# Eight extra 128x128x256 products ahead of each output product in the second attention of a ViT tower

### What is the reference?

```python
def _L1_attn_ref(h_t, ...):
    D_MODEL, N_HEADS, D_K, D_C, D_HR = (256, 8, 128, 32, 32)
    c_q = h_t @ W_DQ + b_DQ
    c_kv = h_t @ W_DKV + b_DKV
    q_c = (c_q @ W_UQ + b_UQ) ...; k_c = (c_kv @ W_UK + b_UK) ...; v_c = (c_kv @ W_UV + b_UV) ...
    q_r = (c_q @ W_QR + b_QR) ...
    k_r = (h_t @ W_KR + b_KR) ...
    attn = softmax(einsum(q, k) * scale)
    o = einsum('bhst,bhtd->bhsd', attn, v_c)
    return o @ W_O + b_O

h = _layernorm(h + _L0_attn_ref(h, ...))
h = _layernorm(h + _L0_ffn_ref(h, ...))
h = _layernorm(h + _L1_attn_ref(h, ...))
h = _layernorm(h + _L1_ffn_ref(h, ...))
```

### What was edited?

Between the waits of the output product and the product itself, eight more matmuls are issued in each step. Their left operand is 128 columns of `n_hl`, their right operand a 256-column piece of it, both resident in SBUF; they write to the upper half of `psO`, which nothing reads after the setup. No wait or signal is added.

```diff
 MIN_TILES = 3
+WARM = 8
...
             def output(st):
                 p, b, _, _ = st.item(6)
                 pe.wait_ge(S("ctx_high"), 2 * p + 2)
                 pe.wait_ge(S("ctx_low"), 2 * p + 2)
                 wait(pe, S("r"), p)
+                for n in range(WARM):
+                    nc.tensor.matmul(psO[:, D:2 * D], n_hl[:, 0, 0, 0:128], n_hl[:, n % 2, n // 2 % DC], start=True, stop=True)
                 products(psO[:, 0:D], lambda a, c: ctx_hl[:, a, c], lambda a, c: n_hl[:, a, c], DC).then_inc(S("projected"), 1)
```

### What does the profiler show before the change?

The page is one execution under the profiler, slowest core; times in us unless marked ns, Lnnn a source line. Parts: engine busy times, 40 slices in busy tenths (PEclk is TensorE's granted clock), DMA queues, the critical chain, the costliest instruction groups (busy, mean ns, idle before and its releaser), DMA issues. The chain is left out here.

```text
span 1481.5 us, 48639 instructions
## 1 busy us (share of the span) xinstructions
PE 1058.7 (71%) x16920; PEld 928.0 (63%) x16921; DVE 931.2 (63%) x3187; ACT 721.0 (49%) x2035; POOL 672.1 (45%) x978
## 2 busy tenths in 40 slices
PE   4888888755577776777774688888565787888880
PEld 3777776645466666666663577777455676777780
DVE  4988888839544444444453677777486565655763
ACT  3766667636322332333331566666355564554541
POOL 5877777606344444444443233333153343333442
PEclk9998899855699999999997555555555899989995
DMA  3011111040332332334421000000233543332224
GB/s 104 27 35 34 38 33 32 18 163 25 102 55 46 64 86 57 81 62 101 131 44 29 18 22 24 21 21 20 76 132 86 134 113 84 94 88 43 40 43 139
DMA packets 62748, 94.93 MB, mean 64 GB/s; under 512 B 10526, under 2 KB 47232, under 8 KB 62016
## 3 DMA queue, kind: packets, MB, share of 16 engines
q1 hardware_dynamic: 41872, 65.55, 14.1%
q0 software_dynamic: 20784, 28.19, 11.3%
HBM read 72.15 MB, written 26.94 MB: 67 GB/s over the span
## 5 line engine op out<-in xcount | busy, mean ns | idle before, releaser
L1051 PE MATMUL e_psH<-e_xt_hl,e_w_hl 128*128 128x128 f16 x4992 | 314.2, 223 | 38.5 <-DVE e_xt_hl L1189 30.4
L1051 PEld LDWEIGHTS e_psH<-e_xt_hl,e_w_hl 128*128 128x128 f16 x4992 | 297.5, 100 | 55.7 <-DVE e_hidden L1223 38.1
L1132 POOL DMA_INDIRECT sum<-e_y,e_y_rows x109 | 182.0, 1670 | 325.1 <-DVE e_y_rows L1185 307.3
L1022 PE MATMUL e_psY<-e_w_hl,e_hid_hl 128*128 128x256 f16 x1740 | 232.8, 288 | 7.0 <-DVE e_hid_hl L1200 6.5
L1022 PEld LDWEIGHTS e_psY<-e_w_hl,e_hid_hl 128*128 128x128 f16 x1740 | 176.7, 103 | 36.5 <-DVE e_hid_hl L1200 10.8
L1032 PE MATMUL e_psX<-routing_eye,e_x 128*128 128x128 f32 x212 | 48.3, 311 | 152.9 <-DMA e_x<-x,e_idx 152.9
L1077 ACT ACTIVATE e_xt_hl<-e_psX 128x256 f16<-128x256 f32 x106 | 40.7, 384 | 225.9 <-PE e_psX L1032 225.9
L1140 POOL DMA_INDIRECT e_x<-x,e_idx x104 | 109.6, 1054 | 87.6 <-POOL e_idx L1138 85.9
L1200 DVE TENSOR_TENSOR e_hid_hl<-e_hidden,e_hid_hl 128x256 f16<-128x256 f32 x290 | 117.3, 422 | 42.5 <-ACT e_hid_hl L1092 38.1
L1107 ACT ACTIVATE e_hidden<-e_psH,e_b 128x128 f32<-128x128 f32 x328 | 101.9, 363 | 80.5 <-PE e_psH L1051 79.3
L1174 DVE TENSOR_SCALAR e_y<-e_psY,e_slot_w 128x256 f32<-128x256 f32 x63 | 30.5, 484 | 165.2 <-DMA sum<-e_y,e_y_rows 163.8
(11 more groups left out here) (269 smaller groups left out, 2534.3 us busy)
## 6 DMA issues: line engine op xcount, KB each, us to landing
plan_w_stage<-experts SPq DMA_DIRECT2D x56, 256.0 KB, 4.3
plan_w_stage<-experts SPq DMA_DIRECT2D x32, 384.0 KB
a_x_in<-patches SPq DMA_DIRECT2D x32, 216.0 KB, 5.0
sum<-x SPq DMA_DIRECT2D x2, 2496.0 KB
x<-a_h SPq DMA_DIRECT2D x128, 37.0 KB
r_x<-x SPq DMA_DIRECT2D x6, 640.0 KB, 5.9
a_x<-sum SPq DMA_DIRECT2D x64, 37.0 KB
plan_w_stage<-experts SPq DMA_DIRECT2D x1, 2048.0 KB
```

The costliest lines, as they stand in the source:

```text
L1022: ins = nc.tensor.matmul(psY[:], hid_hl[:, a, m], down_w(b, z, m), start=m == 0 and (a, z) == (0, 0), stop=m == HC - 1 and a == 1)
L1051: ins = nc.tensor.matmul(psH[k % NB][:, z, mm], up_w(b, a, z, c, 2 * k + mm), xt_hl[:, r, c], start=i == 0, stop=i == 3 * DC - 1)
L1132: nc.gpsimd.indirect_dma_start(out=acc_rows, out_offset=bass.IndirectOffsetOnAxis(ap=y_rows[:, 0:1], axis=0), in_=y[:], in_offset=None, co ...
```

### What were the times without the change?

| | |
|---|---|
| median time of the kernel | 1480.33 us |
| span of the profiled execution | 1481.5 us |
| busy over the span: PE (TensorE matmul) | 1058.7 us, 71% |
| DVE (VectorE) | 931.2 us, 63% |
| ACT (ScalarE) | 721.0 us, 49% |
| POOL (GpSimd) | 672.1 us, 45% |
| output products of the second attention, first to last start | 845.3 to 1056.0 us |

### Did it help?

New time over old: 1.0128, so slower.

The changed kernel takes 1495.18 us (median of 4 runs, 1489.0 to 1505.41) against 1481.03 us (median of 4 runs of the kernel before, 1475.03 to 1482.7). The ratio is 1.0128, with a 95% interval of 1.0076 to 1.018: the change makes it slower, by 11 to 27 us. The medians alone lie 14.15 us apart, in the lower part of that interval.

What follows compares the result with a forecast made beforehand. VectorE, ScalarE and their hand-offs were taken to make the second attention's 6.6 us step; 0 to 0.2 us a step back, 0 to 6 us in all, less a few us while the clock is down, gave 1478 us, range 1460 to 1507 us.

Steps and rivals of the forecast that it cites:

- That TensorE does not set the pace, and that a faster TensorE brings little: Second attention: VectorE hardly ever waits for TensorE's products, so a faster TensorE gives back only 0 to 0.2 us a step.
- That the clock would be granted for most of the stage: Second attention: eight wide products raise TensorE's clock from 0.50 to full for most of the stage; its step falls to 3.6 us.
- That the delay costs nothing once the clock is up: Ahead of the output product: eight products take 0.83 us a step at full clock, 1.65 at half; TensorE stays within VectorE's step.
- The strongest way to the slower side: Second attention: clock at half, TensorE's step 7.2 us against 6.6; about 1500 us, up to 1519; slower by over 0.5%: 0.32.

### Why was the prediction wrong?

The main cause: the eight products stand in TensorE's queue ahead of the output product and the turn, run mostly at half clock, and so hold both up by more than VectorE and ScalarE have to spare, about 1.66 us in a step in which all of them do; nothing that the higher clock gives elsewhere reaches the path. The kernel went from 1481.03 us to 1495.18 us, ratio 1.0128, where 1478 us was forecast. With the same eight products moved to the start of the step, where TensorE was idle, it took 1480.07 us, ratio 0.999 (0.9959 to 1.0022), at a clock raised as much.

Point by point:

- **That TensorE does not set the pace, and that a faster TensorE brings little: right.** The prediction took 0 to 0.2 us a step. With the products at the start of the step the mean clock of the stage rose from 0.53 to 0.75 and the time did not move. In that run a step with TensorE at half clock throughout took 6.83 us and the same step of the loop body at full clock 6.73 us.
- **That the clock would be granted for most of the stage: wrong in size, and it missed where.** This is the step that failed. The mean rose only to 0.71, so of the stage's time some 42% was at full clock. Worse, it was not up where the new products ran: three quarters of them ran at half clock (mean 381 ns, against about 270 ns at full and 421 ns at half). TensorE at full clock finished its step early and sat idle for VectorE (1.66 us ahead of the scores in one step of the trace), and the stretch behind this idle time was at half clock again. The Trainium skill, "TensorE: Matmul & The Clock Gate", section "Part 1: The HAM clock gate (the 'warmup' mystery)", has the half clock as the default state that activity releases and idle time brings back. The order of the rows agrees: full clock in the latents (0.46 us for six), idle time, then half clock (0.69 us for the same six one step later). The kernel before agrees less: TensorE was busy for 6.03 us of the 6.46 us of a step, and still at half clock. That products which make TensorE early also bring their own clock down is argued from that order; no run isolates it.
- **That the delay costs nothing once the clock is up: right, and it shows that the clock was the failing step.** The prediction read 0.8 us between the end of the output product and the residual add, had the products cost 1.65 us at half clock and 0.83 us at full, and took the second. In the changed kernel's trace 25 residual adds lie in 190 us. In the three steps in which all eight products ran at full clock (0.87 us up to the output product), the add waited for ScalarE as it had before, and ScalarE did not wait for the turn; in the other 22 both waits were there.
- **What the half clock would do to the slack: not worked out.** At half clock the delay is twice the 0.8 us, and the residual add's wait for the output product went from 0.4 us to 24.7 us in 190 us. The slack behind the output product was not read at all. The turn ended 0.45 us before ScalarE took it (ended at 959.13 us, copied from 959.58 us), and this was the smaller slack. ScalarE now waited 20.4 us for it. With the products between output product and turn, the wait for the output product no longer showed and the 24 steady steps still took 178.7 us, against 179.8 us in the changed kernel and 170.8 us before.
- **The strongest way to the slower side: near in size, wrong in mechanism.** It summed TensorE's work, 5.5 + 1.65 = 7.2 us against a step of 6.6 us, and had about 1500 us. The measured time lies inside the stated range, 1460 to 1507 us, but the side of it that holds it was priced for this mechanism. The kernel is not slower because TensorE has more work than time: the same work ahead of the scores cost nothing, at a mean clock of 0.75. The terms were off, too, and that the size came near is luck in part. The 6.6 us were an average: the loop's steps took 7.1 us (170.8 us for 24) and the last five 5.1 us. And TensorE was busy for 159.0 of 190 us, so for 6.0 us of a loop step and not 5.5 us. With these figures the sum would be 7.6 us against 7.1 us, an estimate for TensorE at half clock throughout. No run kept it there with the eight products in, so that case is not tested.
- **Left out: the end of the pipeline.** In the last five steps there are fewer products left to overlap with, and VectorE waits for the output product itself (up to 3.2 us, against 1.5 us before). They went from 25.6 us to 30.1 us, a third of the 13.7 us that the stage lost. Some of it comes with the instructions themselves: with eight products of 16 by 16 columns instead, these five steps took 27.3 us (one trace).

What fixes the size is then this: 9.0 us in 24 steady steps, 0.37 us a step, 4.4 us in the last five, and 1.0 us in the filling of the pipeline (27.6 us against 26.6 us from the setup to the first residual add). The steady steps lose much less than the 1.2 us by which ScalarE waits for the turn in a step with all eight at half clock. Part of that is made good within the step: VectorE's wait for the load of the next pair falls from 14.9 us to 1.5 us in 190 us, so idle time that had been there anyway is filled. How much of it comes back in that way alone was not isolated.

That the place counts and not the instructions is shown from two more sides. Eight products of 16 by 16 columns in the same place cost nothing that the times show (1.0006, 0.9978 to 1.0034), and with four of full size in the same place the ratio was 1.0026 (0.9992 to 1.0061), not told apart from no change, though the stage was 4.1 us longer in its trace. Ahead of the queries, behind output product and turn, the eight gave 1.0041 (1.0018 to 1.0064). About half of that run's loss lay in the steady steps (174.4 us against 170.8 us for 24) and half in the filling of the pipeline (30.5 us against 26.6 us), where the queries are waited for at once. Between output product and turn the filling took 29.0 us. So each place has its own slack in the filling, in the loop and in the last steps; only ahead of the scores did TensorE's idle time hold the products nearly everywhere.

### What carries over to other kernels?

Products that are only there to raise TensorE's clock have to stand where TensorE would idle, behind everything of the step that another engine waits for; ahead of a product that is waited for, they are a delay at the lower clock. Before adding them, read whether any engine on the path waits for TensorE at all: here VectorE did not, and the higher clock brought nothing that shows even when it cost nothing (ratio 0.999, 0.9959 to 1.0022). And for a delay in an in-order queue read the slack of every result behind it, not only of the next one, and ask what fills the queue in the first and last steps of the pipeline. All this is shown for one kernel and one pipeline.

### What did the runs show of the hardware?

- The granted clock differed within a step, with what TensorE had done before: it was 1.00 from 952.39 to 957.13 us of the changed kernel, fell in the 1.65 us of idle time behind it, and was 0.50 from 958.78 to 962.50 us. Idle time did not always bring it down: with the eight products ahead of the scores TensorE was granted 1.00 for a whole step of 6.73 us in which it was busy for 5.64 us.
- The new products' own clock depended on their place: with the eight products ahead of the output product their median duration was 420 ns (half clock), while ahead of the scores it was 273 ns (full clock; the mean was 329 ns), at stage means of 0.71 and 0.75.
- In the kernel before, TensorE was busy for 6.03 us of the 6.46 us of a step (953.06 to 959.52 us) at a granted clock of 0.50. Being busy alone did not raise the clock there; four wide products a step took the mean of the stage to 0.65, and eight to 0.71 to 0.78, depending on their place.
- Eight tiny products left the clock at 0.53.
